# Matmuls of zeros in the idle stretches of TensorE, in an eleven-stage decoder on eight cores

## The chip, the cores and the metric

The kernel runs on one Trainium2 chip, on eight of its cores. Each core runs the same program on its own copy of the inputs, with no exchange between cores. The time is that of the slowest core, in microseconds (us) of the device; a version is judged by the median of several executions. The engines of a core are TensorE (PE, matrix products; PEld are its loads of the stationary operand), VectorE (DVE), ScalarE (ACT), GpSimd (POOL), and SyncE (SP), which issues the transfers.

## The reference

The input `x` is 8 batches of 256 rows of 128 numbers, the context `ctx` 8 batches of 64 rows. Four layers (L0 to L3) follow each other; each has an attention, a cross attention onto `ctx` and a feed-forward part, each on the normalised rows and added back:

```
x = x + L0_attn(ln(x));  x = x + L0_xattn(ln(x), ctx);  x = x + L0_ffn(ln(x))
x = x + L1_attn(ln(x));  x = x + L1_xattn(ln(x), ctx);  x = x + L1_ffn(ln(x))
x = x + L2_attn(ln(x));  x = x + L2_xattn(ln(x), ctx);  x = x + L2_ffn(ln(x))
x = x + L3_attn(ln(x));  x = x + L3_xattn(ln(x), ctx);  x = x + L3_ffn(ln(x))
```

- L0_attn is a linear attention of 8 heads in chunks of 64 rows; L0_xattn has one head; L0_ffn is one linear layer whose input is rounded to fp8 with one scale for the whole tensor. That scale needs all eight batches, so every core computes L0 for all eight and L1 to L3 for its own batch alone.
- L1_attn, L2_attn and L3_attn are causal attentions of 16 heads (L1 through low-rank projections and with rotated positions, L3 with rotated pairs and a gated feed-forward part of its own, L3_attn_ffn). L1_xattn, L2_xattn and L3_xattn attend to the 64 context rows, the last with low-rank additions to its weights.
- L1_ffn is a mixture of 16 experts and two shared ones, of which each row takes 2. L2_ffn has 64 gated experts of which each row takes 8, L3_ffn 8 experts of 512 hidden units of which it takes 2. The kernel computes all experts for all rows and weights the hidden values with the router's weights, which are zero for the experts that a row doesn't take.

## The kernel before, in words

Everything lives in SBUF. Every stage (L0_attn with L0_xattn, L0_ffn, L1_attn, and so on to L3_ffn) is one block of code with one instruction stream for each engine. At a block's end all engines meet: each drains its own work, and none begins the next block before all are through. In the trace of the profiled core the stages take, in order, 113.3 us (L0_attn with L0_xattn), 10.7 (L0_ffn), 48.0 (L1_attn), 11.0 (L1_xattn), 21.2 (L1_ffn), 33.5 (L2_attn), 21.1 (L2_xattn), 64.3 (L2_ffn), 31.5 (L3_attn), 14.7 (L3_attn_ffn), 27.7 (L3_xattn) and 46.3 us (L3_ffn).

Within a block the order on an engine is that of the code. Semaphores alone tie the engines together; an engine that waits holds up all that stands behind the wait.

- **A stage's head.** VectorE normalises the stage's two tiles of 128 rows (L107, L120) and counts `h_ready`; TensorE waits for it and transposes the rows (L826 in the three head attentions, L1468 in the mixtures L2_ffn and L3_ffn), and the projections follow.
- **A stage's end.** TensorE's last product or transposes (L1199 in L2_xattn, L1515 in the mixtures) go to PSUM, and VectorE adds them to `x` and takes the statistics of the next normalisation.
- **L0's cross attention** (L357 to L430). It works in four turns of two batches each. `in_turns` writes the steps of TensorE in a fixed rotation: scores of a turn (a bias row at L401 and products with the mapped keys at L404), transposes of the probabilities of the turn before (L414), transposes of the next rows (L391), outputs (L426). The softmax between scores and transposes runs on VectorE and ScalarE. PSUM banks 1 and 2 take the transposed probabilities by turns.
- **Head attention** (`head_attention`, used by L1_attn, L2_attn, L3_attn). The masks go into PSUM by bf16 products of `ident_bf` with `late_keys` (L767), the scores by products of 32 lanes (L769), then VectorE takes row maxima (L994).
- **Mixtures** (`mixture`, L1387 on, used by L2_ffn and L3_ffn). `up(n)` multiplies the rows with the first weights of a group of experts (L1492), ScalarE and VectorE form the hidden values, `down(n)` multiplies them with the second weights into one PSUM bank (L1480). The router runs beside it on VectorE. Its weights are transposed by TensorE (L1501), stored to memory and read back spread over all partitions (`L_ffn_spread`, through SyncE's queue); GpSimd multiplies the hidden values of the routed experts with them (L1438 in L2_ffn, L1444 in L3_ffn), and only then can `down` of the first routed group run. `own_first` is the number of that group.
- **L1_ffn** is `l1_mixture`, L1_xattn is `whole_cross`, L2_xattn and L3_xattn are `cross_attention` (L3 with `lora` true), L0_ffn is `quantised_linear`.

## Time and profile before

| what | value |
|---|---|
| time, three runs | 448.39, 446.90, 443.72 us; median 446.9 us |
| profiled execution | 446.82 us |
| its slowest core, number 6: span | 445.4 us |
| spans of the eight cores | 436.6 to 445.4 us |
| granted clock of TensorE, mean of core 6 (others 0.796 to 0.815) | 0.808 |
| busy: TensorE, its weight loads | 317.2 us (71%), 220.5 us (50%) |
| busy: VectorE, ScalarE, GpSimd | 201.8 (45%), 133.7 (30%), 69.7 us (16%) |
| transfers | 25.24 MB, mean 57 GB/s |

The span goes from the first to the last instruction of a core. The granted clock is given as a share of 2.4 GHz; the other level seen in the rows is 0.50, 1.2 GHz. A timeline row of "x3" is a group of three like instructions: its start, and the time from the first one's start to the last one's end. In square brackets stands how long the engine had been idle before it and whose work ended the wait ("PEq" is TensorE's sequencer, "issue" a time in which it waited for nothing that the profile shows). Lxxx is a line of the kernel.

### The profile page before, as it was taken

Reading aid. Unit: us, or ns where it says so; the run is one execution under the profiler, and the core shown is the slowest. Engines: PE = TensorE matmul, PEld = TensorE weight load, DVE = VectorE, ACT = ScalarE, POOL = GpSimd, SP = SyncE. Lnnn points to the kernel's source line nnn. Section 1 sums busy time; section 2 is a strip of 40 time slices with the busy share of each in tenths; the row PEclk is TensorE's granted clock in tenths of the full one; section 3 lists DMA queues with packets and bytes.
Section 4 is the critical chain, followed back from the end, with each engine's and each line's share of the span. In section 5 each row is a group of like instructions: output and inputs, shape, how many; then the busy total and the mean of one; then the engine's idle time right before and its main releaser. Section 6 shows DMA issues by size and latency. Waiting matters only on the chain. (4 is left out here: it accounts for less than half of the span.)

```text
span 445.4 us, 6541 instructions; the slowest of 8 cores (436.6 to 445.4 us)
## 1 busy us (share of the span) xinstructions
PE 317.2 (71%) x2319; PEld 220.5 (50%) x2326; DVE 201.8 (45%) x677; ACT 133.7 (30%) x300; POOL 69.7 (16%) x89
## 2 busy tenths in 40 slices
PE   1899997696156894493785657699857676649596
PEld 0677774575044553342143346488732454426485
DVE  4745676647747615476633345212147322232000
ACT  3266646452011051101052232212124321305251
POOL 1311221000003000000101000274311001000592
PEclk9999999855558897585697759979969976657899
DMA  7950000000000003970000000990073000000200
GB/s 198 315 193 4 1 1 2 0 0 0 3 1 0 1 3 76 313 274 0 0 1 1 0 1 6 165 203 11 2 243 134 3 1 1 0 0 2 95 0 13
DMA packets 11505, 25.24 MB, mean 57 GB/s; under 512 B 968, under 2 KB 8400, under 8 KB 10192
## 3 DMA queue, kind: packets, MB, share of 16 engines
q1 hardware_dynamic: 11472, 24.82, 20.0%
q8 instruction: 19, 0.31, 0.3%
q14 instruction: 14, 0.11, 0.1%
HBM read 24.61 MB, written 0.20 MB: 56 GB/s over the span
## 5 line engine op out<-in xcount | busy, mean ns | idle before, releaser
L1492 PE MATMUL psum<-L_ffn_hT,experts_L_ffn 128*128 128x256 f32 x192 | 50.0, 406 | 2.9 <-DVE L_ffn_hidden L1566 2.6
L1492 PEld LDWEIGHTS psum<-L_ffn_hT,experts_L_ffn 128*128 128x128 f32 x192 | 38.7, 205 | 10.7 <-issue 4.4
L1480 PE MATMUL psum<-L_ffn_hidden,experts_L_ffn 128*128 128x256 f32 x128 | 33.4, 401 | 9.0 <-POOL L_ffn_hidden L1444 4.6
L128 DVE TENSOR_TENSOR x<-x,psum 128x256 f32<-128x256 f32 (+1 forms) x10 | 5.3, 526 | 60.4 <-PE psum L1515 43.7
L1480 PEld LDWEIGHTS psum<-L_ffn_hidden,experts_L_ffn 128*128 128x128 f32 x128 | 25.6, 202 | 13.5 <-POOL L_ffn_hidden L1444 5.0
L1566 DVE TENSOR_TENSOR L_ffn_hidden<-L_ffn_gate,psum 128x512 f32<-128x512 f32 x17 | 11.7, 688 | 33.7 <-ACT L_ffn_gate L1528 33.6
L1438 POOL TENSOR_TENSOR L_ffn_hidden<-L_ffn_hidden,L_ffn_spread 128x512 f32<-128x512 f32 x16 | 20.0, 1264 | 36.4 <-DMA L_ffn_spread<-scratch 27.7
L994 DVE TENSOR_REDUCE L_attn_nmax<-psum 128x16 f32<-128x2048 f32 x9 | 20.5, 2288 | 9.9 <-PE psum L769 5.2
L1444 POOL TENSOR_TENSOR L_ffn_hidden<-L_ffn_hidden,L_ffn_spread 128x512 f32<-128x512 f32 x16 | 19.7, 1266 | 18.0 <-DMA L_ffn_spread<-scratch 17.1
L1528 ACT ACTIVATE L_ffn_gate<-psum 128x512 f32<-128x512 f32 x17 | 10.2, 597 | 39.1 <-PE psum L1492 39.1
L939 ACT ACTIVATE L_attn_p<-psum 128x1024 f32<-128x1024 f32 x18 | 17.4, 1021 | 10.6 <-PE psum L797 10.6
L574 DVE TENSOR_TENSOR l0a_sT<-psum,w_consts 128x1024 f32<-128x1024 f32 x16 | 18.8, 1218 | 3.3 <-PE psum L285 3.3
L1533 ACT ACTIVATE L_ffn_hidden<-psum,w_L_ffn 128x256 f32<-128x256 f32 x32 | 13.4, 470 | 17.5 <-PE psum L1492 17.4
L769 PE MATMUL psum<-L_attn_kz,L_attn_qT 32*128 32x512 f32 x72 | 13.1, 804 | 6.8 <-DVE L_attn_kz L990 6.8
L826 PE MATMUL psum<-w_ident,L_attn_h 128*128 128x128 f32 x6 | 2.0, 433 | 15.9 <-DVE L_attn_h L959 15.9
L754 POOL TENSOR_TENSOR L_attn_qz<-L_attn_qT,w_consts 128x1024 f32<-128x1024 f32 x3 | 5.8, 1931 | 42.5 <-DVE L_attn_qT L987 27.9
L789 PE MATMUL psum<-L_attn_qz,L_attn_kT 32*128 32x512 f32 x72 | 10.3, 638 | 2.3 <-ACT L_attn_mz L935 2.3
L752 POOL TENSOR_TENSOR L_attn_k_rope<-L_attn_turned,L_attn_across 128x1024 f32<-128x1024 f32 x1 | 2.4, 2354 | 60.1 <-DVE L_attn_across L982 60.1
L1236 DVE TENSOR_REDUCE L_xattn_nmax<-psum 128x32 f32<-128x2048 f32 x2 | 4.6, 2292 | 15.7 <-PE psum L1159 15.7
L935 ACT COPY L_attn_mz<-psum 128x512 bf16<-128x512 bf16 x3 | 1.8, 586 | 32.9 <-PE psum L780 32.9
L258 POOL TENSOR_TENSOR l0a_sq<-l0a_raw 128x272 f32<-128x272 f32 x8 | 5.1, 640 | 36.0 <-ACT l0a_raw L451 36.0
L326 PE MATMUL psum<-l0a_sT,l0a_v 128*32 128x128 f32 x256 | 10.3, 279 | 0.0
(435 smaller groups left out, 647.8 us busy)
## 6 DMA issues: line engine op xcount, KB each, us to landing
experts_L_ffn<-in_L_ffn_experts SPq DMA_DIRECT2D x4, 1536.0 KB, 19.1
L_ffn_spread<-scratch SPq DMA_DIRECT2D x8, 512.0 KB, 14.3
experts_L_ffn<-in_L_ffn_experts SPq DMA_DIRECT2D x4, 1024.0 KB, 10.8
w_L_attn<-in_L_attn SPq DMA_DIRECT2D x1, 1360.5 KB, 9.5
x<-in_x SPq DMA_DIRECT2D x4, 256.0 KB, 6.6
experts_L_ffn<-in_L_ffn_experts SPq DMA_DIRECT2D x4, 256.0 KB, 6.3
L_ffn_spread<-scratch SPq DMA_DIRECT2D x1, 1024.0 KB, 4.7
w_L_xattn<-in_L_xattn SPq DMA_DIRECT2D x1, 833.0 KB, 17.0
```

The lines of the kernel that those rows point to most:

```text
L326: last = pe.matmul(o_ps[32 * j:32 * j + 32, g * S + t * P:g * S + (t + 1) * P], v1[:, b % 2, t, g * J + j, :], sT[:, t, g * J + j, :], sta ...
L574: dve.tensor_tensor(sT[:, t].rearrange("p (a c) s -> p a c s", c=2), scores(t), tril_kq.unsqueeze(1).unsqueeze(1).to_broadcast([P, 4, 2, P ...
L769: last = pe.matmul(ps[:, bank + i, :], qT[lane(i), queries], kz[lane(i), :, keys], start=not masked, stop=not latent)
L789: pe.matmul(ps[:, bank + i, :], kT[lane(i), keys], qz[lane(i), :, queries], start=not masked, stop=False)
L939: act.activation(p[:, i // 2, 8 * (i % 2):8 * (i % 2) + 8, :], ps[:, bank:bank + 2, :].rearrange("p a (h s) -> p (a h) s", s=P), ACT.Exp, ...
L994: dve.tensor_reduce(nmax[:, n, :], ps[:, bank:bank + 4, :].rearrange("p a (h s) -> p (a h) s", s=P), X, ALU.max, negate=True).then_inc(s1_ ...
L1438: pool.tensor_tensor(hidden[:, n % RING], hidden[:, n % RING], spread[:, u:u + PAIR, :], ALU.mult).then_inc(hidden_ready, 1)
L1444: pool.tensor_tensor(hidden[:, n % RING], hidden[:, n % RING], spread[:, e:e + 1, :].to_broadcast([P, PAIR, S]), ALU.mult).then_inc(hidden ...
L1480: last = pe.matmul(y_ps, piece(n, j, parts - 1), hidden[:, n % RING, j, :], start=not started, stop=(n == steps - 1 and j == PAIR - 1))
L1492: last = pe.matmul(up_ps(n, i)[:, j * S:(j + 1) * S], piece(n, j, i), hT[:], start=True, stop=True)
L1533: last = act.activation(hidden[:, n % RING, j, :], up_ps(n, 0)[:, j * S:(j + 1) * S], ACT.Gelu, bias=w["b1"][:, PAIR * n + j:PAIR * n + j ...
L1566: dve.tensor_tensor(hidden[:, n % RING].rearrange("p j s -> p (j s)"), gate[:, n % 2].rearrange("p j s -> p (j s)"), up_ps(n, 1), ALU.mult ...
```

## The change

A tile `net.still` of 128 x 512 zeros in bf16 is added, set once by GpSimd at the start of L0. A helper `hold(pe, net, bank, times)` issues `times` matmuls on TensorE: the first 128 columns of the zeros are the stationary operand, all 512 columns the moving one, and the result goes into a whole PSUM bank that nobody reads before it is written anew. It is called at 29 places, with 200 matmuls in all (some are in functions that several stages use):

| stage | calls of `hold` |
|---|---|
| L0 cross attention | 5, 3, 3, 3 before the transposes of the probabilities of the four turns; the wait for the probabilities now stands behind the `hold`, the two waits for PSUM and values ahead of it |
| L0_ffn | 3 at the end |
| L1_attn | 8 at the head, 8 before the scores, 4 at the end |
| L1_xattn | 10 before the transposes of the rows, 4 before those of the probabilities, 5 at the end |
| L1_ffn | 10 at the head, 14 at the end |
| L2_attn | 10 at the head, 4 before the scores, 4 at the end |
| L2_xattn | 6 before the transposes of the rows, 5 at the end |
| L2_ffn | 10 at the head, 14 before the first weighted product (with a wait for the transposed router weights ahead of them), 5 at the end |
| L3_attn | 10 at the head, 4 before the scores, 4 at the end |
| L3_attn_ffn | 10 at the head, 5 at the end |
| L3_xattn | 5 at the end |
| L3_ffn | 10 at the head, 14 before the first weighted product |

The only other edits: the first score turn of L0 waits until `ones_ready` is 2 instead of 1, since the memset of the zeros counts it too.

The diff, with the unchanged lines around each edit cut:

```diff
--- before.py
+++ after.py
@@ -132,6 +132,12 @@
 RESIDUAL_STEPS = 1 + T
+
+
+def hold(pe, net, bank, times):
+
+    for _ in range(times):
+        pe.matmul(net.psum[:, bank, :], net.still[:, 0:P], net.still[:], start=True, stop=True)
@@ -248,6 +254,7 @@
                 pool.memset(ones[:], 1.0).then_inc(ones_ready, 1)
+                pool.memset(net.still[:], 0.0).then_inc(ones_ready, 1)
                 make_constants(pool, net, made)
@@ -394,7 +401,7 @@
                     if c == 0:
-                        pe.wait_ge(ones_ready, 1)
+                        pe.wait_ge(ones_ready, 2)
                         pe.wait_ge(map_ready, 2)
@@ -405,11 +412,12 @@
                 def x_probs_turn(c):
-                    pe.wait_ge(x_p_ready, TT * (c + 1))
                     if c == 0:
...
                         pe.wait_ge(x_pT_ready, c - 1)
+                    hold(pe, net, 1 + c % 2, 5 if c == 0 else 3)
+                    pe.wait_ge(x_p_ready, TT * (c + 1))
                     for t in range(TT):
@@ -820,6 +828,7 @@
+                hold(pe, net, 1, 8 if latent else 10)
                 pe.wait_ge(net.loaded[name], 16)
@@ -869,6 +878,7 @@
                     last.then_inc(v_psum, 1)
+                hold(pe, net, 1 if latent else 0, 8 if latent else 4)
                 pe.wait_ge(q_ready, 1)
@@ -900,6 +910,7 @@
                 final_turn(0)
+                hold(pe, net, 0, 4)
@@ -1143,6 +1154,8 @@
                         pe.matmul(ps[:, i, 0:EACH * C], ident_bf, net.late_context[:], start=True, stop=False)
+                if not lora:
+                    hold(pe, net, 2, 6)
                 pe.wait_ge(h_ready, T)
@@ -1198,6 +1211,7 @@
                 last.then_inc(y_psum, 1)
+                hold(pe, net, 2, 5)
@@ -1463,6 +1477,7 @@
                 pe.wait_ge(net.loaded[name], 16)
+                hold(pe, net, 4, 10)
                 pe.wait_ge(h_ready, T)
@@ -1475,6 +1490,9 @@
                 def down(n):
+                    if E and n == own_first:
+                        pe.wait_ge(wT_ready, 1)
+                        hold(pe, net, 2, 14)
                     pe.wait_ge(hidden_ready, n + 1)
@@ -1514,6 +1532,8 @@
                 last.then_inc(y_psum, 1)
+                if name != "L3_ffn":
+                    hold(pe, net, 2, 5)
@@ -1617,6 +1637,7 @@
                 pe.wait_ge(net.loaded[name], 16)
+                hold(pe, net, 0, 10)
                 pe.wait_ge(h_ready, T)
@@ -1649,6 +1670,7 @@
                 quad(HELD)
+                hold(pe, net, 7, 14)
@@ -1771,6 +1793,7 @@
                 def input_turn(b):
+                    hold(pe, net, 7, 10)
                     pe.wait_ge(h_ready, TT * (b + 1))
@@ -1789,6 +1812,7 @@
                 def probs_turn(b):
+                    hold(pe, net, 7, 4)
                     pe.wait_ge(p_normed, b + 1)
@@ -1815,6 +1839,7 @@
                 in_turn(pe, [(0, score_turn), (-1, probs_turn), (1, input_turn), (-1, output_turn), (1, query_turn), (-1, final_turn)], TURNS)
+                hold(pe, net, 7, 5)
@@ -1984,6 +2009,7 @@
                 in_turn(pe, [(0, product_turn), (1, columns_turn)], TURNS)
+                hold(pe, net, 3, 3)
@@ -2094,6 +2120,7 @@
     net.ident_bf = keep("ident_bf", [P, P], BF16)[:]
+    net.still = keep("still", [P, 4 * P], BF16)
     net.late_keys, net.early_queries = keep("late_keys", [P, 4 * P], BF16), keep("early_queries", [P, 4 * P], BF16)
```

TensorE's instructions in L0's cross attention, second and third turn. L401 and L404 are the scores, L414 (L422 of the changed kernel) the transposes of the probabilities, L391 and L426 the transposes of the next rows and the outputs. Before:

```order
L404 MATMUL psum<-l0a_key_map,l0a_x_hT 128x64 x4
L391 MATMUL psum<-w_ident,l0a_x_h 128x128 x4
L401 MATMUL psum<-l0a_key_bias,l0a_ones 128x256
L404 MATMUL psum<-l0a_key_map,l0a_x_hT 128x64 x4
L414 MATMUL psum<-w_ident,l0a_x_p 64x128 x4
L391 MATMUL psum<-w_ident,l0a_x_h 128x128 x4
L426 MATMUL psum<-l0a_values,l0a_x_pT 128x128 x4
```

Now (L140 is the line of the matmul in `hold`; all lines below it have moved by 7 or more):

```order
L411 MATMUL psum<-l0a_key_map,l0a_x_hT 128x64 x4
L398 MATMUL psum<-w_ident,l0a_x_h 128x128 x4
L408 MATMUL psum<-l0a_key_bias,l0a_ones 128x256
L411 MATMUL psum<-l0a_key_map,l0a_x_hT 128x64 x4
L140 MATMUL psum<-still 128x512 x5
L422 MATMUL psum<-w_ident,l0a_x_p 64x128 x4
L398 MATMUL psum<-w_ident,l0a_x_h 128x128 x4
L434 MATMUL psum<-l0a_values,l0a_x_pT 128x128 x4
```

Five matmuls of zeros stand ahead of the first transposes of probabilities, and each later turn has three at the same place.

TensorE's instructions from the last products of L2_xattn to the first weighted product of L2_ffn; the two branches are the border between the stages. Before:

```order
L1199 MATMUL psum<-w_L_xattn,L_xattn_onT 128x128 x2
L1114 UNCONDITIONAL_BRANCH
L1463 UNCONDITIONAL_BRANCH
L1468 MATMUL psum<-w_ident,L_ffn_h 128x128 x2
L1473 MATMUL psum<-w_L_ffn,L_ffn_hT 128x64 x2
L1492 MATMUL psum<-L_ffn_hT,w_L_ffn 128x256 x4
L1492 MATMUL psum<-L_ffn_hT,experts_L_ffn 128x256 x8
L1501 MATMUL psum<-w_ident,L_ffn_scores 64x128 x2
L1480 MATMUL psum<-L_ffn_hidden,w_L_ffn 128x256 x2
L1492 MATMUL psum<-L_ffn_hT,experts_L_ffn 128x256 x20
L1480 MATMUL psum<-L_ffn_hidden,experts_L_ffn 128x256 x2
```

Now:

```order
L1212 MATMUL psum<-w_L_xattn,L_xattn_onT 128x128 x2
L140 MATMUL psum<-still 128x512 x5
L1125 UNCONDITIONAL_BRANCH
L1477 UNCONDITIONAL_BRANCH
L140 MATMUL psum<-still 128x512 x10
L1483 MATMUL psum<-w_ident,L_ffn_h 128x128 x2
L1488 MATMUL psum<-w_L_ffn,L_ffn_hT 128x64 x2
L1510 MATMUL psum<-L_ffn_hT,w_L_ffn 128x256 x4
L1510 MATMUL psum<-L_ffn_hT,experts_L_ffn 128x256 x8
L1519 MATMUL psum<-w_ident,L_ffn_scores 64x128 x2
L1498 MATMUL psum<-L_ffn_hidden,w_L_ffn 128x256 x2
L1510 MATMUL psum<-L_ffn_hT,experts_L_ffn 128x256 x20
L140 MATMUL psum<-still 128x512 x14
L1498 MATMUL psum<-L_ffn_hidden,experts_L_ffn 128x256 x2
```

Five stand at the end of L2_xattn ahead of the border, ten behind it ahead of the transposes that wait for VectorE, and fourteen ahead of the first product with routed hidden values; nothing else has moved.

## Rows read from the trace of the kernel before

**Rows 1.** By stretch: us, engines' busy us (instructions), granted clock, DMA share, GB/s.
```profile
87.00:108.80 21.80, 19.97 (x76) 15.35 (x76) 10.93 (x38) 10.45 (x38) 0.00 (x0) 0.50 0.00 0
127.00:134.20 7.20, 6.74 (x18) 5.32 (x19) 1.79 (x9) 2.08 (x9) 0.00 (x0) 0.50 0.00 0
...
174.80:191.00 16.20, 8.35 (x29) 6.21 (x30) 6.67 (x35) 2.11 (x8) 0.46 (x3) 0.50 0.96 283
207.20:219.50 12.30, 9.52 (x30) 4.14 (x32) 5.14 (x5) 2.02 (x5) 1.93 (x1) 0.50 0.00 0
238.00:246.00 8.00, 4.88 (x30) 3.30 (x34) 2.16 (x12) 1.58 (x5) 1.53 (x5) 0.63 0.01 2
...
288.50:294.70 6.20, 6.15 (x15) 4.90 (x16) 0.00 (x0) 0.60 (x1) 5.97 (x5) 0.50 1.15 206
326.20:332.00 5.80, 5.29 (x14) 3.85 (x14) 2.00 (x6) 1.60 (x5) 0.00 (x0) 0.50 0.99 309
358.00:362.90 4.90, 4.36 (x11) 3.27 (x12) 0.00 (x0) 1.66 (x2) 0.00 (x0) 0.50 0.02 3
369.70:383.40 13.70, 11.30 (x52) 7.48 (x56) 3.12 (x13) 2.17 (x6) 1.93 (x6) 0.50 0.00 1
...
418.00:421.00 3.00, 2.91 (x7) 2.37 (x8) 0.00 (x0) 0.00 (x0) 3.00 (x4) 0.51 0.00 0
```

**Rows 2.** TensorE's timeline: start us, us, line, out<-in, size, count, [idle before].
```profile
215.66 1.49 PE L767 MATMUL psum<-late_keys,ident_bf 128*128 128x512 bf16 x3 [0.33 <-issue]
217.08 2.09 PE L769 MATMUL psum<-L_attn_kz,L_attn_qT 32*128 32x512 f32 x8
...
220.28 1.14 PE L769 MATMUL psum<-L_attn_kz,L_attn_qT 32*128 32x512 f32 x8
...
263.90 3.66 PE L1492 MATMUL psum<-L_ffn_hT,w_L_ffn 128*128 128x256 f32 x8
267.39 1.89 PE L1492 MATMUL psum<-L_ffn_hT,experts_L_ffn 128*128 128x256 f32 x8
...
334.07 0.81 PE L767 MATMUL psum<-late_keys,ident_bf 128*128 128x512 bf16 x3 [0.16 <-issue]
```

**Rows 3.** All of L767: duration in ns min/median/max, first and last start, forms.
```profile
L767 PE MATMUL psum<-late_keys,ident_bf x21: 379/379/634, 148.0 to 337.0; 128*128 128x512 bf16 x21
```

**Rows 4.** TensorE's timeline, cross attention of L0.
```profile
79.11 1.16 PE L357 MATMUL psum<-l0a_Wo,l0a_onT 128*128 128x128 f32 x8
80.20 0.69 PE L401 MATMUL psum<-l0a_key_bias,l0a_ones 1*128 1x256 f32 x2
80.82 1.10 PE L404 MATMUL psum<-l0a_key_map,l0a_x_hT 128*128 128x64 f32 x8
81.76 0.61 PE L391 MATMUL psum<-w_ident,l0a_x_h 128*128 128x128 f32 x4
...
87.00 1.06 PE L414 MATMUL psum<-w_ident,l0a_x_p 128*64 128x128 f32 x4 [2.23 <-ACT l0a_x_p L518]
...
94.50 1.06 PE L414 MATMUL psum<-w_ident,l0a_x_p 128*64 128x128 f32 x4
...
101.25 1.06 PE L414 MATMUL psum<-w_ident,l0a_x_p 128*64 128x128 f32 x4
```

**Rows 5.** TensorE's timeline, around borders and after the two scatters.
```profile
207.20 0.66 PE L826 MATMUL psum<-w_ident,L_attn_h 128*128 128x128 f32 x2 [7.06 <-DVE L_attn_h L959]
...
256.82 0.98 PE L1199 MATMUL psum<-w_L_xattn,L_xattn_onT 128*128 128x128 f32 x4 [0.46 <-ACT L_xattn_onT L1228]
261.87 0.66 PE L1468 MATMUL psum<-w_ident,L_ffn_h 128*128 128x128 f32 x2 [4.06 <-DVE L_ffn_h L120]
...
288.55 2.07 PE L1480 MATMUL psum<-L_ffn_hidden,experts_L_ffn 128*128 128x256 f32 x4 [4.39 <-POOL L_ffn_hidden L1438]
...
418.09 2.08 PE L1480 MATMUL psum<-L_ffn_hidden,experts_L_ffn 128*128 128x256 f32 x4 [4.63 <-POOL L_ffn_hidden L1444]
```

**Rows 6.** VectorE's timeline at the border ahead of L2_ffn.
```profile
259.18 0.25 DVE L107 BATCH_NORM_AGGREGATE moments<-stats 128x2 f32<-128x6 f32 x2 [0.39 <-PEq L1114]
```

## The prediction, made before the changed kernel was run

> **What bounds the kernel now.** The page first: TensorE is busy 71% of the span, no other engine over 45%, and its granted clock is not one number. So I read the table by stretches of time, which gives busy time and clock together, then TensorE's timeline for single groups, then the vector engine's at a stage border. The stages run one after the other, and inside a stage the engines hand short pieces to each other, so the end moves with whatever is last in each stretch. The chain that ended last is traced back only to 397.3 us and cannot rank the stages before it.
>
> The table shows ten stretches in which TensorE works while only 1.2 of 2.4 GHz are granted (0.50; 0.63 and 0.51 where a stretch holds a little of both levels) [rows 1]. They last 99.1 us together, and TensorE is busy in 79.5 us of them. Each follows a time in which it had little to do: a stage border, a wait for a scatter through memory, a chain of small vector work. What that costs is seen on equal work at both levels: eight matmuls of 256 columns take 3.66 us at 1.2 GHz and 1.89 us at 2.4, eight of the lane matmuls 2.09 and 1.14 us, three bf16 ones of 512 columns 1.49 and 0.81 us [rows 2]. About 0.49 of the time goes away with the higher clock.
>
> **The price of an added matmul.** Each is bf16, 128 x 128 by 512 columns, the shape of L767 and of nothing else that matters. One alone takes 379 ns at 2.4 GHz and 634 ns at 1.2 [rows 3]; three in a row then leave (0.81 - 0.38)/2 = 0.215 us and (1.49 - 0.63)/2 = 0.43 us for each further one [rows 2]. The change adds 200: 43 us at 2.4 GHz, 86 us at 1.2. Everything hangs on how much of this lies in waits. No semaphore of the computation depends on them; behind them on TensorE's queue stand the next real matmuls, and at a stage's end the drain that the border waits for. The other new instruction, one memset of zeros on GpSimd before it waits for a load, and the two waits that are now met earlier, cost nothing: GpSimd has 16% busy, and the semaphores named were reached long before.
>
> **Where they fit.** At the border between L2_xattn and L2_ffn, the last matmuls start at 256.82 and end 0.98 later, at 257.80 [rows 5]; the vector engine starts the next stage at 259.18, released by the border [rows 6], and the next matmul starts at 261.87 [rows 5]. The end's five fit into 1.38 us at 2.4 GHz (1.08 us) and are 0.75 too long at 1.2 (2.15 us). The head's ten have 2.69 us: 2.15 at 2.4 GHz fits, 4.3 at 1.2 is 1.6 too long. So a border costs nothing at 2.4 GHz and 2.35 us at 1.2. The longest wait at a border, 7.06 us ahead of L2_attn [rows 5], gets fourteen and ten, 5.2 us at 2.4 GHz. The fourteen of L2_ffn and L3_ffn have waits of 4.39 and 4.63 us [rows 5], which the spread of the weights through memory sets whatever TensorE does: 3.0 us fits, 6.0 is 1.6 and 1.4 too long. In the cross turns of L0 only the first five have a wait, of 2.23 us [rows 4]; the other nine stand where TensorE works without a pause, and cost their time (1.9 us at 2.4 GHz, 3.9 at 1.2) until the faster clock opens waits there.
>
> **What 2.4 GHz throughout would give.** Stretch by stretch from [rows 1], busy time times 0.49, and how much of it I put on the path:
> - cross turns of L0 (87 to 108.8): by turns. A full turn, from L414 at 94.50 to L414 at 101.25, takes 6.75 us and is TensorE's; at 2.4 GHz the same five groups take 0.61 + 0.61 + 1.16 + 0.69 + 1.10 = 4.2 us (the first two by L391, the third by eight of L357), with three added 4.8 [rows 4]. Two such turns give back 2.7 + 2.0, the two short ones at the end 0.7 + 0.8: 6.2.
> - L1_attn (127): 3.3, of which the vector engine's rotations leave 0.7 on the path: 2.3.
> - L1_xattn and L1_ffn (174.8): 4.1, but the products wait behind the router, so only the small hand-overs count, 0.6: 2.5.
> - L2_attn (207.2): 4.7, of which the row maxima on the vector engine hide 0.4: 2.8.
> - L2_xattn (238): 2.4, at 0.8: 1.9.
> - L2_ffn after its wait (288.5): TensorE alone is last, 3.0.
> - L3_attn (326.2): 2.6, at 0.8: 2.1.
> - L3_attn_ffn (358): all of 2.1.
> - L3_xattn (369.7): all of 5.5, since the merged weights stand first in the chain.
> - L3_ffn after its wait (418): 1.4.
>
> Sum 29.8 us. The shares between 0.6 and 0.8 are estimates; their ends are 0 (the stretch is all someone else's) and 1, which would make 18.2 and 35.3 of it. Shorter stretches at 1.2 GHz are not counted, nor is a loss by more traffic into PSUM, which no row shows.
>
> **What I expect of it.** The clock will not be at 2.4 throughout. Five terms follow a stretch that the added matmuls cover nearly whole or need only a short one to be lifted (L2_attn, L2_ffn, L3_attn, L3_attn_ffn, L3_ffn: 11.4 us), and I take them whole. The other five have gaps left open, or no added work at their head (L3_xattn), or are reached at 1.2 GHz because nothing is added in the 8 us of vector work before them (L1_attn): 18.4 us, of which half, 9.2. Against these 20.6 stand 0.7 us for L1_attn's head (eight at 1.2 GHz, 3.4 us, in a wait of 2.7) and one further border reached at 1.2, 2.35: 3.0 us. Net 17.6 us. The profiled execution took 446.8 us (its span of 445.4 and 1.4 around it), level with the median of 446.9, so **429 us**.
>
> **A rule that speaks against it.** The ten rows at half clock say that 79.5 us of work ran at 1.2 GHz, worth up to 39 us [rows 1]. The Trainium skill, in "TensorE: Matmul & The Clock Gate", Part 1, says that for modelling, the warm-up penalty is under 1% of a typical kernel's span. By that rule the gain is at most 4.5 us and the time 442 us; by the rows it is 29.8. The trace does not agree for this kernel, which falls back to the lower clock at nearly every border. A second one: between 87 and 108.8 us TensorE is busy 19.97 of 21.80 us and still keeps 1.2 GHz [rows 1], while half of its groups there are transposes. The same page's Part 4 says that transposes do not count as busy in the same way. Were busy time alone enough, the nine uncovered matmuls would be a loss of 1.9 us; by the rule they lift the clock and the stretch gives 6.2.
>
> **The rivals.**
> - All at 2.4 GHz: 446.8 - 29.8 and some 3 us for borders that fit by only 0.2 to 0.5 us: 420 us. For it: every site is 2.2 to 3 us long in a wait of about the same length. Against it: the gaps named above. 0.25.
> - Little is lifted: the clock rises where it rose before, only sooner by a few us, and what that gives is eaten by overruns in those borders that are still reached at 1.2 GHz: 442 to 447 us. The skill's 1% would fall here. 0.13.
> - Slower: matmuls whose operands are all zero are not work to whatever grants the clock. Then the clock stays as it is and TensorE drags them: nine borders at about 2.2 us (2.35 where ten and five stand, less at the three with four or six), 3.9 us in the cross turns, 0.7, 1.6 and 1.4: 27 us, 474 us. It decides as soon as fewer than about half of the borders are met at 2.4 GHz. Against it: between 215.66 and 219.5 us the added masks of L2_attn, whose operands are an identity and a table half of zeros, make up much of the work at 1.2 GHz, and the next group runs at 2.4 [rows 2]. All zero is still another case. With it I count a mixed end above 451 us. 0.17.
> - The forecast: 0.45.
>
> **The numbers.** From no change this kernel's measurement can tell about 1%, 4.5 us. Faster by more: 0.45 + 0.25 and 0.03 of the second rival, 0.73. Within 1%: 0.10. Slower: 0.17. Eight times in ten it lies between 414 and 448: the forecast, the first rival and the second; left out are the slower rival and the ends below 414. The forecast's own range is 423 to 436, by one share more or less on its halves.
>
> **What would show it.** The mean granted clock rises from 0.81 to about 0.9 and is near 1.00 from 288 to 295 and from 358 to 363. Eight of L1492 at the head of L2_ffn take 1.9 instead of 3.7 us; a full cross turn falls from 6.75 to about 5 us; the gap between the border and the first real matmul stays near 2.7 us. L2_ffn and L3_ffn get shorter after their waits by 3.0 and 1.4 us, and the waits themselves stay. Wrong I would be if added matmuls at the borders take 0.43 us each in the new trace, if the next stage's first matmul starts right behind the last of them, or if the vector engine's times grow while they run.

## The result, and the profile after

Before: 445.8 us (median of five executions, 443.7 to 448.4). The changed kernel: 428.5 and 428.8 us. The ratio is **0.961, 95% interval 0.955 to 0.968**, so 17 us are gained; forecast were 429 of 446.9 us, 0.960. The median of all five executions of the changed kernel is 435.8 us, since in three of them, and in none of the kernel before, cores of one die ran at a lower clock; all ratios and times of stages below leave such executions out.

TensorE is busy 80% of the span instead of 71%: its 200 matmuls of zeros take 54.9 us. No other engine's busy time moved by more than 1 us. Spans and granted clocks (0.808 on core 6 before):

```profile
core 3: 427.5 us, clock 0.899
...
core 7: 415.7 us, clock 0.928
die 0 (median of its cores): 424.7 us, clock 0.907
die 1 (median of its cores): 421.2 us, clock 0.916
```

The table by stretches, of core 3, the slowest. Each stretch runs from the same first to the same last matmul as the stretch at the same place in [rows 1], the columns are the same:

```profile
85.82:105.38 19.56, 17.59 (x86) 12.51 (x84) 10.77 (x37) 10.08 (x37) 0.00 (x0) 0.75 0.00 1
124.47:130.82 6.35, 5.89 (x19) 4.67 (x19) 1.63 (x9) 2.08 (x9) 0.00 (x0) 0.58 0.00 0
169.63:182.51 12.88, 9.29 (x49) 5.23 (x50) 5.72 (x27) 2.11 (x8) 0.46 (x3) 1.00 0.97 286
197.91:206.70 8.79, 6.42 (x36) 2.94 (x37) 5.33 (x5) 1.91 (x5) 1.93 (x1) 1.00 0.01 2
226.80:234.46 7.66, 5.75 (x40) 3.83 (x44) 2.77 (x13) 1.57 (x5) 1.42 (x5) 0.85 0.00 0
279.99:283.49 3.50, 3.50 (x16) 3.11 (x17) 0.00 (x0) 0.60 (x1) 3.50 (x3) 1.00 1.11 210
314.77:318.08 3.31, 2.85 (x15) 2.33 (x16) 1.16 (x4) 0.37 (x1) 0.00 (x0) 1.00 0.97 354
346.75:349.86 3.11, 2.65 (x12) 2.18 (x13) 0.00 (x0) 1.84 (x3) 0.00 (x0) 1.00 0.00 0
356.54:365.57 9.03, 6.31 (x56) 4.20 (x55) 2.67 (x12) 2.17 (x6) 1.93 (x6) 1.00 0.00 1
401.62:403.29 1.67, 1.67 (x9) 1.49 (x8) 0.00 (x0) 0.00 (x0) 1.67 (x2) 1.00 0.00 0
```

Seven of the ten are now wholly at 2.4 GHz. They last 75.9 us together, 23 less than the 99.1 of [rows 1]. The kernel gained 18. So some 5 us were given back elsewhere, and the times of the stages show where. A stage is measured here from VectorE's last instruction of one stage to its last of the next, as the mean over the eight cores, in us:

| stage | before | changed | forecast gain | measured gain |
|---|---|---|---|---|
| L0_attn, L0_xattn | 112.4 | 108.7 | 3.1 | 3.7 |
| L0_ffn | 10.7 | 10.7 | 0 | 0 |
| L1_attn | 47.5 | 45.0 | 0.45 | 2.5 |
| L1_xattn, L1_ffn | 11.0, 21.1 | 9.5, 18.8 | 1.25 | 3.8 |
| L2_attn | 33.6 | 31.1 | 2.8 | 2.5 |
| L2_xattn | 21.4 | 21.0 | 0.95 | 0.4 |
| L2_ffn | 62.2 | 63.1 | 3.0 | -0.9 |
| L3_attn | 32.7 | 30.6 | 2.1 | 2.1 |
| L3_attn_ffn | 15.1 | 12.8 | 2.1 | 2.3 |
| L3_xattn | 27.3 | 23.7 | 2.75 | 3.6 |
| L3_ffn | 45.3 | 47.5 | 1.4 | -2.2 |
| one more border at 1.2 GHz | | | -2.35 | (in the rows above) |
| sum (mean span) | 440.4 | 422.6 | 17.55 | 17.8 |

The total came out as forecast, but the two large mixtures got longer where they should have got shorter. TensorE's timeline of the changed kernel (start, duration, and in brackets the idle time before and its releaser), core 3, from the end of L2_xattn to the first weighted product of L2_ffn:

```profile
245.47 1.22 PE L1212 MATMUL psum<-w_L_xattn,L_xattn_onT 128*128 128x128 f32 x4 [0.46 <-ACT L_xattn_onT L1242]
246.49 2.34 PE L140 MATMUL psum<-still 128*128 128x512 bf16 x5
249.28 2.32 PE L140 MATMUL psum<-still 128*128 128x512 bf16 x10 [0.45 <-PEq L1125]
251.88 0.44 PE L1483 MATMUL psum<-w_ident,L_ffn_h 128*128 128x128 f32 x2 [0.28 <-DVE L_ffn_h L120]
...
255.06 1.89 PE L1510 MATMUL psum<-L_ffn_hT,experts_L_ffn 128*128 128x256 f32 x8
261.39 3.75 PE L1510 MATMUL psum<-L_ffn_hT,experts_L_ffn 128*128 128x256 f32 x8 [4.45 <-DVE L_ffn_hidden L1586]
265.07 1.12 PE L1519 MATMUL psum<-w_ident,L_ffn_scores 128*64 128x128 f32 x4
...
267.18 8.82 PE L1510 MATMUL psum<-L_ffn_hT,experts_L_ffn 128*128 128x256 f32 x40
275.84 3.19 PE L140 MATMUL psum<-still 128*128 128x512 bf16 x14
279.99 1.13 PE L1498 MATMUL psum<-L_ffn_hidden,experts_L_ffn 128*128 128x256 f32 x4 [0.96 <-POOL L_ffn_hidden L1452]
```

The stage's head works: the ten fit into the wait (0.28 us stay open) and the stage begins at 2.4 GHz. Since TensorE is faster there, it reaches its next wait earlier, the one for hidden values that stand behind the router's work on VectorE, and sits idle for 4.45 us. The hidden values are late, too: the wait ends 13.9 us into the stage instead of 13.3, since the five at the end of L2_xattn, at 1.2 GHz, held the border: VectorE stood there for 1.60 us instead of the 0.39 of [rows 6]. Behind that wait TensorE's clock has fallen: eight matmuls take 3.75 us instead of 1.9, and the router's transposes (L1519), from which the weights go out to memory, start 2.4 us late. The first weighted product starts 31.6 us into the stage (mean of the cores) instead of 28.6. On core 3 it waits 0.96 us for GpSimd; on five of the eight cores it follows the fourteen without a wait.

The same in L3_ffn, same core, where in addition the fourteen find no wait:

```profile
385.12 1.97 PE L1510 MATMUL psum<-L_ffn_hT,experts_L_ffn 128*128 128x256 f32 x8
389.08 0.92 PE L1519 MATMUL psum<-w_ident,L_ffn_scores 128*8 128x128 f32 x4 [1.98 <-DVE L_ffn_scores L1396]
390.45 1.22 PE L1523 MATMUL psum<-L_ffn_wT,w_L_ffn 8*128 8x256 f32 x2 [0.45 <-ACT L_ffn_wT L1566]
391.59 5.91 PE L1510 MATMUL psum<-L_ffn_hT,experts_L_ffn 128*128 128x256 f32 x16
397.66 1.10 PE L1510 MATMUL psum<-L_ffn_hT,experts_L_ffn 128*128 128x256 f32 x4 [0.16 <-ACT L_ffn_hidden L1553]
398.60 3.18 PE L140 MATMUL psum<-still 128*128 128x512 bf16 x14
401.62 1.03 PE L1498 MATMUL psum<-L_ffn_hidden,experts_L_ffn 128*128 128x256 f32 x4
```

Sixteen matmuls of experts take 5.91 us, those before the clock rose again being at 1.2 GHz (the same sixteen took 1.99 and 1.97 us on core 3 of the kernel before), and the product starts as soon as the zeros let it: no idle time stands before L1498. It starts 21.6 us into the stage instead of 18.3.

### The profile page after: what moved, and what is told of

Its sections match the earlier page's. It is cut to its first block and busy times, and to the rows that moved or that the text cites. A ratio compares the mean times of both kernels' runs of the same rounds, so it can differ in the third digit from the quotient of the medians.

```text
span 427.5 us, 6942 instructions; the slowest of 8 cores (415.7 to 427.5 us)
## 1 busy us (share of the span) xinstructions
PE 340.8 (80%) x2526; PEld 220.2 (52%) x2526; DVE 201.9 (47%) x677; ACT 133.6 (31%) x300; POOL 70.3 (16%) x90
## 5 line engine op out<-in xcount | busy, mean ns | idle before, releaser
L140 PE MATMUL psum<-still 128*128 128x512 bf16 x200 | 54.9, 420 | 5.8 <-PEq L1632 1.4
L140 PEld LDWEIGHTS psum<-still 128*128 128x128 bf16 x200 | 20.5, 107 | 32.2 <-issue 15.8
L1498 PE MATMUL psum<-L_ffn_hidden,experts_L_ffn 128*128 128x256 f32 x128 | 31.0, 380 | 1.0 <-POOL L_ffn_hidden L1452 1.0
L1586 DVE TENSOR_TENSOR L_ffn_hidden<-L_ffn_gate,psum 128x512 f32<-128x512 f32 x17 | 11.7, 688 | 32.7 <-ACT L_ffn_gate L1548 32.5
L1498 PEld LDWEIGHTS psum<-L_ffn_hidden,experts_L_ffn 128*128 128x128 f32 x128 | 24.2, 190 | 4.8 <-POOL L_ffn_hidden L1452 1.5
L1458 POOL TENSOR_TENSOR L_ffn_hidden<-L_ffn_hidden,L_ffn_spread 128x512 f32<-128x512 f32 x16 | 20.0, 1271 | 16.2 <-DMA L_ffn_spread<-scratch 13.3
L950 ACT ACTIVATE L_attn_p<-psum 128x1024 f32<-128x1024 f32 x18 | 17.4, 1021 | 13.8 <-PE psum L805 13.8
L582 DVE TENSOR_TENSOR l0a_sT<-psum,w_consts 128x1024 f32<-128x1024 f32 x16 | 18.8, 1218 | 3.3 <-PE psum L292 3.3
L1553 ACT ACTIVATE L_ffn_hidden<-psum,w_L_ffn 128x256 f32<-128x256 f32 x32 | 13.3, 471 | 16.1 <-PE psum L1510 16.0
L797 PE MATMUL psum<-L_attn_qz,L_attn_kT 32*128 32x512 f32 x72 | 11.7, 721 | 2.3 <-ACT L_attn_mz L946 2.3
L777 PE MATMUL psum<-L_attn_kz,L_attn_qT 32*128 32x512 f32 x72 | 10.3, 638 | 3.1 <-DVE L_attn_kz L1001 3.1
L301 PE MATMUL psum<-w_ident,l0a_h 128*128 128x128 f32 x16 | 3.7, 317 | 9.4 <-ACT l0a_h L451 9.4
L265 POOL TENSOR_TENSOR l0a_sq<-l0a_raw 128x272 f32<-128x272 f32 x8 | 5.1, 640 | 33.8 <-ACT l0a_raw L459 33.8
```

Source lines behind the costliest of these rows:

```text
L140: pe.matmul(net.psum[:, bank, :], net.still[:, 0:P], net.still[:], start=True, stop=True)
L582: dve.tensor_tensor(sT[:, t].rearrange("p (a c) s -> p a c s", c=2), scores(t), tril_kq.unsqueeze(1).unsqueeze(1).to_broadcast([P, 4, 2, P ...
L777: last = pe.matmul(ps[:, bank + i, :], qT[lane(i), queries], kz[lane(i), :, keys], start=not masked, stop=not latent)
L797: pe.matmul(ps[:, bank + i, :], kT[lane(i), keys], qz[lane(i), :, queries], start=not masked, stop=False)
L950: act.activation(p[:, i // 2, 8 * (i % 2):8 * (i % 2) + 8, :], ps[:, bank:bank + 2, :].rearrange("p a (h s) -> p (a h) s", s=P), ACT.Exp, ...
L1458: pool.tensor_tensor(hidden[:, n % RING], hidden[:, n % RING], spread[:, e:e + 1, :].to_broadcast([P, PAIR, S]), ALU.mult).then_inc(hidden ...
```

## Experiments

Twelve kernels were run, each beside runs of the kernel before. Stage times in us (means over the cores; some stages are left out, and `borders` and `no14_l2` have no row):

| run | L0 | L0_ffn | L1_attn | L1_xattn | L2_attn | L2_xattn | L2_ffn | L3_attn_ffn | L3_xattn | L3_ffn | ratio |
|---|---|---|---|---|---|---|---|---|---|---|---|
| before | 112.4 | 10.7 | 47.5 | 11.0 | 33.6 | 21.4 | 62.2 | 15.1 | 27.3 | 45.3 | 1 |
| changed | 108.7 | 10.7 | 45.0 | 9.5 | 31.1 | 21.0 | 63.1 | 12.8 | 23.7 | 47.5 | 0.961 |
| no14_l3 | 110.5 | 10.7 | 44.5 | 9.6 | 30.3 | 21.2 | 63.4 | 12.8 | 25.2 | 44.5 | 0.950 |
| live_data | 111.1 | 10.7 | 43.4 | 9.7 | 30.9 | 21.1 | 63.4 | 12.8 | 24.4 | 46.7 | 0.958 |
| narrow | 112.5 | 10.7 | 47.5 | 10.7 | 33.8 | 21.1 | 60.3 | 15.1 | 27.3 | 44.2 | 0.991 |
| half | 111.3 | 10.7 | 46.8 | 10.4 | 34.0 | 21.3 | 61.9 | 13.8 | 26.7 | 43.8 | 0.990 |
| cross_only | 110.0 | 10.7 | 47.0 | 11.0 | 33.5 | 21.4 | 62.0 | 15.0 | 27.4 | 44.4 | 0.990 |
| heads_only | 112.2 | 10.7 | 45.9 | 10.7 | 32.1 | 21.0 | 65.3 | 12.6 | 26.8 | 44.8 | 0.991 |
| router | 109.8 | 10.7 | 43.4 | 9.5 | 31.3 | 20.8 | 61.0 | 12.8 | 24.7 | 45.8 | (0.949) |
| inner_cross | 110.5 | 10.7 | 44.8 | 9.6 | 30.5 | 19.9 | 59.8 | 12.8 | 23.7 | 43.4 | (0.940) |
| filled | 109.1 | 12.9 | 43.5 | 9.8 | 30.5 | 19.9 | 60.1 | 12.8 | 21.8 | 43.4 | 0.944 |
| filled2 | 111.8 | 10.4 | 45.2 | 9.5 | 31.3 | 20.0 | 59.4 | 12.8 | 21.8 | 43.2 | 0.946 |

A ratio in brackets is of a single execution to the median before and has no interval. From core to core L0 varies by up to 10 us and L1_attn by up to 5, by where the clock happens to fall, so single figures of these two are good to about 1.5 us. L3_ffn differs by 0.9 between the kernel before and `cross_only`, which adds nothing there.

**Is it the clock, and do zeros count?** (`live_data`)

```diff
-                pool.memset(net.still[:], 0.0).then_inc(ones_ready, 1)
+                pool.wait_ge(net.loaded["L0_attn"], 16)
+                pool.tensor_copy(net.still[:].rearrange("p (g s) -> p g s", s=P), w["Wk"].unsqueeze(1).to_broadcast([P, 4, P])).then_inc(ones_ready, 1)
```

> The changed kernel with the tile of zeros filled with a weight matrix (random numbers, four copies side by side) instead of zeros. Theory 1: to whatever grants the clock a matmul of zeros is a matmul, so every stage is the same within 0.5 us and the ratio stays 0.96. Theory 2: zeros count for less than numbers do, so with numbers the stretches that are still at 1.2 GHz (three in L0, the later parts of L2_xattn and L3_xattn) are lifted too and the ratio falls to 0.945 or less. Theory 3: numbers draw more power and the clock falls more often: ratio over 0.97.

Ratio 0.958 (0.951 to 0.965), the changed kernel's 0.961 within it; outside L0 and L1_attn no stage differs by more than 0.8 us (theory 1 had said 0.5). As far as these runs can tell, zeros lift the clock as numbers do. The slower rival of the prediction is refuted, and with it the idea that better data would do more. The Trainium skill, in "TensorE: Matmul & The Clock Gate", Part 1, advises to benchmark with random data, since zeroed inputs run unthrottled under its limit for peak current; here the two cannot be told apart.

**How much of it is needed?** (`narrow`, `half`)

```diff
-        pe.matmul(net.psum[:, bank, :], net.still[:, 0:P], net.still[:], start=True, stop=True)
+        pe.matmul(net.psum[:, bank, 0:P], net.still[:, 0:P], net.still[:, 0:P], start=True, stop=True)
```

> The changed kernel with the same 200 matmuls of zeros, but each of 128 columns instead of 512, so TensorE is busy in the idle stretches for about a quarter of the time. Theory 1: what lifts the clock is how busy TensorE is, and a quarter is not enough: most of the gain goes, mean clock 0.81 to 0.84, 438 to 446 us, ratio 0.98 to 1.00. Theory 2: it is enough that TensorE is not idle for long: the clock stays at 0.91 and the shorter matmuls cost less where they overrun, ratio 0.95.

Ratio 0.991 (0.987 to 0.994), mean clocks 0.815 to 0.837. Theory 1 holds outside the two large mixtures: with a quarter of the columns every other stage is within 0.5 us of before. The table by stretches of its core 6, first, sixth and the last three of the ten:

```profile
86.56:109.28 22.72, 20.90 (x85) 16.29 (x85) 10.93 (x38) 10.39 (x38) 0.00 (x0) 0.50 0.00 1
...
289.35:294.32 4.97, 4.97 (x16) 4.20 (x17) 0.00 (x0) 0.60 (x1) 4.44 (x4) 0.70 1.16 202
...
358.55:363.90 5.35, 4.89 (x12) 3.68 (x13) 0.00 (x0) 2.04 (x3) 0.00 (x0) 0.50 0.00 0
370.68:384.27 13.59, 11.19 (x56) 7.07 (x55) 3.29 (x12) 2.17 (x6) 1.93 (x6) 0.51 0.00 1
416.00:417.73 1.73, 1.73 (x11) 1.55 (x9) 0.00 (x0) 0.26 (x1) 1.73 (x3) 1.00 0.00 0
```

In the cross turns, L3_attn_ffn and L3_xattn the clock is 0.50 or 0.51 as in [rows 1], and the cross turns are 0.9 us longer than there: the 14 small matmuls in them are pure cost. Behind the waits of L2_ffn and L3_ffn it is 0.70 and 1.00 instead of 0.50 and 0.51, and there the whole gain of this run lies, where the changed kernel lost: L2_ffn is 1.9 us shorter than before and L3_ffn 1.1, of which 0.9 may be chance (`cross_only`, which adds nothing there, has 44.4). Before, the clock fell at the weights' wait of L2_ffn on all eight cores; with fourteen short matmuls ahead it fell on four (0, 2, 5, 6) and held on the others, as on core 3:

```profile
279.77 0.94 PE L140 MATMUL psum<-still 128*128 128x128 bf16 x14
281.98 1.13 PE L1498 MATMUL psum<-L_ffn_hidden,experts_L_ffn 128*128 128x256 f32 x4 [1.26 <-POOL L_ffn_hidden L1452]
```

So at this wait theory 2 was partly right: a short filling was enough on some cores and cost less.

```diff
-    for _ in range(times):
+    for _ in range((times + 1) // 2):
```

> The changed kernel with every count halved and rounded up: 105 matmuls of zeros at the same 29 places, full width. Theory: the waits must be filled nearly whole, so half of the count gives less than half of the gain: ratio 0.98 to 0.985. Rival: it is enough to break each idle time, and half of the work also overruns less (L3_ffn 1.5 us shorter by its seven): ratio 0.955 to 0.965.

Ratio 0.990 (0.987 to 0.994), clocks 0.842 to 0.868. The rival falls; the theory was even too hopeful. 105 of 200 matmuls, in the same 29 places and at full width, bring a quarter of the gain. At most places the waits must be filled nearly whole; only in the two mixtures, where the changed kernel lost, does half of it do better (61.9 and 43.8 us).

**Which places?** (`cross_only`, `borders`, `heads_only`) All other calls of `hold` are taken out of the changed kernel, in `borders` and `heads_only` also the added wait for `wT_ready`:

```diff
 cross_only: keeps   hold(pe, net, 1 + c % 2, 5 if c == 0 else 3)   and nothing else
 borders:    keeps   the eleven calls of `hold` at stages' heads and ends (138 matmuls)
 heads_only: keeps   those at the heads (84 matmuls)
```

> The kernel before with the 5, 3, 3, 3 matmuls of zeros in the cross turns of L0 and nothing else. Theory: they alone account for what L0 gained (112.4 to 108.7 us, mean over the cores): the clock rises within the four turns, they cost 2 to 3 us themselves and give about 6 back. L0 108.5 to 110.5 us, every other stage as before, ratio 0.991. Rival: the nine that have no wait are dragged at 1.2 GHz and L0 is no shorter alone than before: 112 to 115 us, ratio 1.00 to 1.005.

Ratio 0.990 (0.984 to 0.995), every other stage within 1 us of before. L0 falls to 110.0 us; per core it lies between 108.2 and 112.7. The theory holds in kind, with 2.4 us instead of 3.7. What decides is when the clock is lifted. On core 3 of the changed kernel a full turn (from the transposes at 94.06 to those at 99.12) takes 5.06 us, its three zeros included, against the 6.75 us of [rows 4]; on core 2 of `no14_l3` the clock stays low for 20 us, and a turn takes 8.03:

```profile
97.47 1.06 PE L422 MATMUL psum<-w_ident,l0a_x_p 128*64 128x128 f32 x4
...
105.50 1.06 PE L422 MATMUL psum<-w_ident,l0a_x_p 128*64 128x128 f32 x4
```

That core's L0 takes 117.8 us, 5 more than before the change. Among 68 cores of nine runs with these matmuls, the 39 with up to 7.7 us at 1.2 GHz in this part have an L0 of 106.0 to 112.2 us, the 8 with 20 to 24 us one of 112.5 to 117.8. What decides when the clock falls or rises there stays open.

> The kernel before with the matmuls of zeros at the stages' heads and ends alone (138 of the 200); none in L0's cross turns, before the scores, before the probabilities of L1_xattn, or before the weighted products. Theory: the fall at the borders is what matters. From the stages of the changed kernel: L1 to L3 without the two mixtures gain 14.5 us, L3_ffn gains 0.5 to 1, L2_ffn loses or gains up to 2; 424 to 432 us, ratio 0.955 to 0.965, as good as the whole change or better. Rival: the clock falls again inside the stages when the inner ones are missing (L1_attn, L2_attn, L1_xattn as long as before), and half of the gain is gone: ratio 0.98.

A single execution: 435.5 us of 447.0, 0.974, between theory and rival. No stage time is read for it.

> The kernel before with the matmuls of zeros at the stages' heads alone (84 of the 200): none at the ends, none inside a stage. Theory: a border is one idle time of 4 to 5 us, of which the head's ten fill 2.2 to 4.3; that breaks it well enough, and the ends' four or five add little. Ratio as with heads and ends, whose one undisturbed execution gave 435.5 of 447.0 us, 0.974. Rival: a matmul that comes only after the border finds the clock already fallen, the ten run at 1.2 GHz and overrun their 2.7 us by 1.6: ratio 0.985 to 1.00, and the stages behind short ones (L1_xattn, L3_attn_ffn) as long as before (11.0 and 15.1 us).

Ratio 0.991 (0.987 to 0.995), five executions of 438.4 to 443.0 us. The theory falls and the ratio lies in the rival's range: the heads alone bring 4 us, and with the ends one execution gave 11.5. The rival's mechanism is not the whole truth either: L3_attn_ffn is down to 12.6 us, L1_xattn only to 10.7. L3_xattn keeps 26.8 us where the changed kernel, with the five ahead of its border, has 23.7. That speaks for filling a border on both sides, but `borders` is one execution, and which stages its ends shortened is not shown. Part of what the heads won was lost again: L2_ffn takes 65.3 us, 3.1 more than before. TensorE idles 4.44 us at the router's wait as in the changed kernel, and the first weighted product starts 31.7 us into the stage, although nothing is added ahead of it. So most of the delay comes from the router's wait and not from the fourteen.

**The fourteen ahead of the weighted products** (`no14_l3`, `no14_l2`)

```diff
-                    if E and n == own_first:
+                    if E and n == own_first and name == "L2_ffn":      (no14_l3)
+                    if E and n == own_first and name == "L3_ffn":      (no14_l2)
```

> The changed kernel without the fourteen matmuls of zeros ahead of the first weighted product of L3_ffn; those of L2_ffn stay. Theory from the trace of the changed kernel: there they have no wait to hide in, since the router's weights have come back from memory when TensorE reaches them (on core 3 they run from 398.60 to 401.78 us and the product starts at 401.62), so they are 3.0 us on the path. L3_ffn gets 3.0 us shorter, 44.5 to 45 us instead of 47.5, the whole 3 us faster than the changed kernel, ratio to the kernel before 0.954. Rival, the step of the prediction: a wait of about 4.6 us hides them and they lift the clock, so without them L3_ffn gets 1.4 us longer, ratio 0.965.

Ratio 0.950 (0.941 to 0.959), L3_ffn 44.5 us instead of 47.5: minus 3.0, as the theory had it. On core 3 the experts' matmuls end and the product follows without a wait:

```profile
389.69 4.35 PE L1510 MATMUL psum<-L_ffn_hT,experts_L_ffn 128*128 128x256 f32 x14
393.88 1.03 PE L1498 MATMUL psum<-L_ffn_hidden,experts_L_ffn 128*128 128x256 f32 x4
```

> The changed kernel without the fourteen ahead of the first weighted product of L2_ffn; those of L3_ffn stay. Theory: here the wait is there (0.84 us of it is left open in the changed kernel), and without them TensorE idles about 4 us, falls to 1.2 GHz and runs its first product groups there: L2_ffn 2.5 to 3 us longer, ratio 0.968. Rival: the router chain decides this stage and the clock after the wait would be high anyway: no change within 0.5 us, ratio 0.961.

A single execution, 432.7 of 447.8 us (0.966), near the theory's 0.968. The stage is read on cores 4 to 7. There the weights come back at different times, and that splits the cores. On core 5 the wait is short and the clock holds; on core 7 it is long, and the product and what follows run for the most part at 1.2 GHz (a granted clock of 0.60):

```profile
274.90 1.13 PE L1498 MATMUL psum<-L_ffn_hidden,experts_L_ffn 128*128 128x256 f32 x4 [1.86 <-POOL L_ffn_hidden L1452]
```

```profile
279.09 1.78 PE L1498 MATMUL psum<-L_ffn_hidden,experts_L_ffn 128*128 128x256 f32 x4 [3.58 <-POOL L_ffn_hidden L1452]
280.67 2.97 PE L1510 MATMUL psum<-L_ffn_hT,experts_L_ffn 128*128 128x256 f32 x8
```

L2_ffn takes 61.6 and 61.8 us on cores 5 and 6, 65.0 and 67.4 on cores 7 and 4, against 62.6 to 63.8 on the cores of the changed kernel, with the fourteen. They are an insurance: they cost 1.2 us where the wait is short and save 2 to 4 where it is long. Since the slowest core counts, they should pay, as the one execution (432.7 us against 428.5 and 428.8) has it.

**What was lost at the router, taken back** (`router`, then `inner_cross`)

```diff
                 def up(n):
+                    if groups and n == 2:
+                        hold(pe, net, 3, 16)
...
                     if E and n == own_first + WEIGHTS_AT:
+                        if not groups:
+                            hold(pe, net, 3, 8)
                         pe.wait_ge(router.routed, 1)
```

> The changed kernel without the fourteen of L3_ffn, and with matmuls of zeros in the wait for the router: 16 ahead of the third group of experts in L2_ffn (a wait of 4.4 us at 2.4 GHz), 8 ahead of the transposes of the router's weights in L3_ffn (a wait of 2.0 us). Theory: in the changed kernel TensorE reaches these waits earlier, idles longer and falls to 1.2 GHz just behind them (11.5 to 18.4 us into L2_ffn, 9.6 to 16.5 into L3_ffn), which sends the router's weights out 2.8 us later than before in L2_ffn. With the waits filled L2_ffn falls from 63.1 to 59 to 61 us, L3_ffn from 44.5 to 41.5 to 43.5; ratio 0.935 to 0.943 against 0.950 without. Rival: the way of the weights through memory decides and varies by itself, so L2_ffn gains less than 1 us: ratio 0.948 to 0.952.

A single execution, 424.3 of 447.0 us: 0.949, the ratio of the rival. The stages tell more. L2_ffn falls from 63.4 to 61.0 us (60.1 to 62.7), within the theory's range. L3_ffn was to fall and rose from 44.5 to 45.8 us: on four cores it takes 43.8 to 44.2, on the others 46.8 to 48.2, where the clock fell about 19 us into the stage, at the wait for the weights that the fourteen no longer cover. The run after it, the same in this place, has 42.8 to 43.2 on seven cores. `filled` shows the wait filled in L2_ffn (core 4):

```profile
248.85 1.89 PE L1523 MATMUL psum<-L_ffn_hT,experts_L_ffn 128*128 128x256 f32 x8
250.58 3.62 PE L140 MATMUL psum<-still 128*128 128x512 bf16 x16
255.18 1.96 PE L1523 MATMUL psum<-L_ffn_hT,experts_L_ffn 128*128 128x256 f32 x8 [0.98 <-DVE L_ffn_hidden L1601]
```

1.96 us where the changed kernel needs 3.75 behind the same wait. That confirms the cause of L2_ffn's loss.

```diff
+                pe.wait_ge(s1_read, 1)
+                hold(pe, net, 2, 4)
                 pe.wait_ge(m_step, 4)
...
+                hold(pe, net, 2, 2)
                 for n in range(2):
                     pe.wait_ge(s2_read, n + 1)
...
+                hold(pe, net, 2, 3)
                 pe.wait_ge(oT_ready, 1)
...
+                hold(pe, net, 3, 4)
                 pe.wait_ge(on_ready, 1)
```

> The kernel of the run before with further matmuls of zeros inside L2_xattn and L3_xattn: 4 after the row maxima are read, 2 before the products with the probabilities, 3 and 4 before the two pairs of transposes. Theory: these stages fall to 1.2 GHz in their second half because each wait is short but they come one after the other; filled, L2_xattn goes from 21.1 to 19 to 20 us and L3_xattn from 24.5 to 22 to 23. Together 3 us, ratio 0.006 lower. Rival: waits of 0.5 to 0.9 us are too short for 0.43 to 0.86 us of matmuls and their sums, so each costs a little and the stages stay within 0.5 us or get longer.

A single execution of 420.2 us, 0.940. L2_xattn 19.9 instead of 20.8 us, L3_xattn 23.7 instead of 24.7: 1.9 us of the 3 expected. On core 0 of `router` three of the four waits were 1.91, 0.70 and 0.91 us, and the fourth was none; which of them gave the gain is not shown.

**Filling L0_ffn and L3_xattn as well** (`filled`, `filled2`)

```diff
 head of L0_ffn:  +  hold(pe, net, 3, 18)   ahead of   pe.wait_ge(amax_ready, 1)
 columns_turn:    +  hold(pe, net, 3, 12)   ahead of   pe.wait_ge(hq_ready, b + 1)
 L3_xattn:        +  hold(pe, net, 5, 3), 3, 2, 2   ahead of the waits for merged_ready, k_ready, hT_ready, q_ready
 L2_ffn:          -  hold(pe, net, 2, 14)   +  hold(pe, net, 2, 10)
```

> The kernel with the router's and the cross attentions' waits filled, and three more edits: 18 and 12 matmuls of zeros in L0_ffn's two long waits (8.6 and 3.3 us), 3, 3, 2 and 2 in the short waits at the head of L3_xattn, and 10 instead of 14 ahead of the first weighted product of L2_ffn. Theory: L1_attn begins at 2.4 GHz and gets 1.5 to 2.5 us shorter, L3_xattn 1 us, L2_ffn 0.9 us; with 0.940 for the one undisturbed execution of the kernel without them, ratio 0.930 to 0.935. Rival: the 18 begin at 1.2 GHz and take up to 7.7 us, the 12 up to 5.2 us, and L0_ffn gets 1 to 2 us longer (10.7 before), which eats L1_attn's gain: ratio 0.937 to 0.942.

Ratio **0.944 (0.940 to 0.949)**, four executions of 416.8 to 421.0 us, mean clocks 0.951 to 0.973. That is short of both ranges. The rival holds for L0_ffn: it grew from 10.7 to 12.9 us. The wait of 8.6 us for which the 18 were sized holds the border in it. TensorE's timeline, core 4:

```profile
107.46 6.48 PE L140 MATMUL psum<-still 128*128 128x512 bf16 x18 [4.78 <-PEq L249]
113.78 0.27 PE L2027 MATMUL psum<-w_ident,L_ffn_amax 128*128 128x128 f32 x1
```

4.78 us are over before the first of them can start, so only 3.8 were left for 6.48. L3_xattn came down to 21.8 us, 1.9 less than in `inner_cross`.

```diff
+                hold(pe, net, 1, 9)         at the end of L0
-                hold(pe, net, 3, 18)
+                hold(pe, net, 3, 8)
-                    hold(pe, net, 3, 12)
+                    hold(pe, net, 3, 7)
```

> The run named filled with its matmuls of zeros in and ahead of L0_ffn cut to what the waits hold at 1.2 GHz: 9 at the end of L0 (a wait of 4.8 us with the border), 8 instead of 18 ahead of the transposed maximum (3.8 us behind the border), 7 instead of 12 ahead of the quantised rows (3.3 us). Theory: the 18 overran, since the wait of 8.6 us that they were sized for held the border in it; sized apart, L0_ffn is back at 10.7 us and L1_attn keeps its start at 2.4 GHz: 2 us less than filled, ratio 0.938 to 0.942. Rival: fewer matmuls leave the clock at 1.2 GHz when L1_attn begins, which costs 1.5 to 2.5 us there: ratio 0.942 to 0.947, as before.

Ratio 0.946 (0.940 to 0.952), no better. L0_ffn is back at 10.4 us as the theory says, but L1_attn takes 45.2 us instead of 43.5, as the rival says, and L0 111.8 instead of 109.1: three of its cores had 17 to 24 us at 1.2 GHz in the cross turns. The two can't be told apart by their ratios, nor from the single execution of `inner_cross` (0.940); `filled` is the best with an interval.

## Why the prediction was right, and where not

- **The mechanism** held. The clock was what could be won, the added matmuls of zeros do lift it, and equal work takes about half the time. The Trainium skill's rule that the warm-up costs under 1% of a span ("TensorE: Matmul & The Clock Gate", Part 1) would have left 4.5 us; the changed kernel gained 17 and `filled` 25, so for this kernel, whose clock falls at nearly every border and not once, the trace decides against it.
- **The price of one** held: fourteen take 3.19 us at 2.4 GHz (0.22 each from the second on), five 2.34 us at 1.2 (0.43).
- **Terms taken whole.** L2_attn, L3_attn and L3_attn_ffn gave 2.5, 2.1 and 2.3 us for 2.8, 2.1 and 2.1. The stretches behind the waits of L2_ffn and L3_ffn shrank too, from 6.2 to 3.5 and from 3.0 to 1.7 us [rows 1]. Yet the stages lost 0.9 and 2.2 us.
- **The step that failed: "the waits themselves stay".** Two errors are in it. First, a faster TensorE reaches the wait for the router sooner, idles 4.45 instead of 2.6 us and falls there, where it had not fallen before; the prediction asked what comes behind each lifted stretch only at the borders. The first weighted product of L2_ffn came 3.0 us later, of which 0.6 were already lost when that wait ended, and the `router` run took 2.4 us of the stage back. Second, the waits of 4.39 and 4.63 us [rows 5] were read on core 6, the slowest, and slow for just this reason: its L3_ffn took 48.5 us, that of the others 43.5 to 45.6. Core 3 of the kernel before shows the same two waits as 2.48 and 1.85 us:

```profile
282.90 1.53 PE L1480 MATMUL psum<-L_ffn_hidden,experts_L_ffn 128*128 128x256 f32 x4 [2.48 <-POOL L_ffn_hidden L1438]
```

```profile
409.55 1.89 PE L1480 MATMUL psum<-L_ffn_hidden,experts_L_ffn 128*128 128x256 f32 x4 [1.85 <-POOL L_ffn_hidden L1444]
```

  Over all eight cores the wait was 2.3 to 5.0 us in L2_ffn, but 0 to 1.9 us in L3_ffn on every core except number 6. Fourteen, 3.0 us, do not fit into 1.85, and in the changed kernel even that was gone, since the sixteen matmuls ahead ran partly at 1.2 GHz. So in L3_ffn all 3.0 us were on the path (`no14_l3`). Instead of 4.4 us won the two mixtures lost 3.1, a miss of 7.5.
- **Terms that were halved** came in larger and made up for it. L1_xattn and L1_ffn gave 3.8 of the 4.1 us at 2.4 GHz, not 0.6 of it and half of that. L1_attn gave 2.5 instead of 0.45, and L3_xattn 3.6 instead of 2.75 although nothing is added at its head, since the five at the end of L3_attn_ffn carried the clock over the border (26.8 us in `heads_only`, which lacks them, and 23.7 in the changed kernel). Only L2_xattn gave less, 0.4 instead of 0.95; `inner_cross` shows that short waits inside it were the reason for at least 0.9 us.
- **The total is in part luck.** 17.6 us were forecast and 17.8 came, because errors cancelled: the mixtures missed by 7.5 us and L2_attn and L2_xattn by 0.9, the other stages gave 6.2 more than forecast, and the 2.35 us set aside for one more border made up the rest.
- **The border.** Forecast were 0.75 us for an end's five at 1.2 GHz and 1.6 for a head's ten. Ahead of L3_ffn the border released VectorE 1.56 us after its last work instead of 0.39 [rows 6], so the end cost 1.17, more than forecast, because the time that the border itself takes had been counted as room:

```profile
380.97 0.25 DVE L107 BATCH_NORM_AGGREGATE moments<-stats 128x2 f32<-128x6 f32 x2 [1.56 <-PEq L1125]
```

  The head cost 0.15 us: the clock rose while the ten ran (3.00 us), and the next matmul started 2.84 us behind the border instead of 2.69 [rows 5, 6]. So two of the signs that were to show the prediction wrong were seen here: an end's five at 0.43 us each, and a first matmul right behind the ten. They cost 1.3 us at this border.
- **The cross turns** gave 3.7 us for 3.1. The Trainium skill's rule that transposes do not count as busy in the same way ("TensorE: Matmul & The Clock Gate", Part 4) fits this place: TensorE was busy 0.92 of the stretch at 1.2 GHz and is busy 0.90 of it now at a mean of 0.75. No run shows transposes alone.
- **The rivals.** "All at 2.4 GHz" was put at 420 us; `filled`, with more places filled and clocks up to 0.97, took 420.8, and the changed kernel did not get there. The slower one (zeros do not count) is refuted by the changed kernel itself.
